# The order of transposes and linear pieces in an attention slot of a two-layer cross-attention decoder: one and one, or two and two

### Which function is being tuned?

```python
def attention(q, k, v, mask):                      # L0: self, then cross
    scores = jnp.einsum('bhqd,bhkd->bhqk', q, k) / jnp.sqrt(jnp.float32(HD))
    scores = scores * mask - 10000.0 * (1.0 - mask)
    probs = jax.nn.softmax(scores, axis=-1)
    return jnp.einsum('bhqk,bhkd->bhqd', probs, v)
...
x = hidden_states + attention(...) @ w_ao + b_ao   # q, k, v from layernorm(hidden_states)
x = x + attention(...) @ w_co + b_co               # q from layernorm(x), k and v from encoder_states
return x + gelu(layernorm(x) @ w1 + b1) @ w2 + b2
# L1: the same cross-attention with a mask of the keys, then an MLP
```

### What does the change do?

Within a slot, TensorE transposed an item, did a quarter of the linear job, and so on four times. Now it transposes items 0 and 1 one behind the other, does quarters 0 and 1, transposes items 2 and 3, and does quarters 2 and 3. A layer-norm tile that some slots transpose in the middle (`amid`) still stands between quarter 1 and item 2. The order of transposes among themselves, the two banks, and all other engines' programs are as before. `linear(u, s, quarter)` does the quarter of the slot's jobs; in a few slots there is no job.

```diff
                 scores(u, s)
                 if not (u in OPENS and s < 2):
                     values(quad - 2)
-                for g in range(G):
+                for g in (0, 2):
                     if not opening:
                         item_turn(G * (quad - 1) + g)
+                        item_turn(G * (quad - 1) + g + 1)
                     linear(u, s, g)
-                    if g == 1 and amid:
+                    linear(u, s, g + 1)
+                    if g == 0 and amid:
                         tile_turn(amid)
```

### What does the profiler show before the change?

The page is one execution under the profiler, slowest core; times in us unless marked ns, Lnnn a source line. Parts: engine busy times, 40 slices in busy tenths (PEclk is TensorE's granted clock), DMA queues, the critical chain, the costliest instruction groups (busy, mean ns, idle before and its releaser), DMA issues.

```text
span 2197.3 us, 43552 instructions
## 1 busy us (share of the span) xinstructions
PE 2104.5 (96%) x16769; PEld 1597.8 (73%) x16769; DVE 1272.6 (58%) x2401; ACT 1497.3 (68%) x3364; POOL 685.9 (31%) x633
## 2 busy tenths in 40 slices
PE   4999999989999999979999999999999989999999
PEld 3677677757767776758888887677777757888887
DVE  4888888887888888882323325454545453323322
ACT  4888888878888888883343325888888894424522
POOL 3322212152251405164342343140404152441420
PEclk9999999999999999989999999999999999999999
DMA  5001002021121102213222134010102022232121
GB/s 169 11 1 46 15 22 67 16 82 44 49 68 49 49 26 73 68 44 113 74 82 88 57 116 158 1 60 21 60 16 65 20 88 65 85 106 96 58 90 45
DMA packets 73716, 135.52 MB, mean 62 GB/s; under 512 B 8252, under 2 KB 8872, under 8 KB 73512
## 3 DMA queue, kind: packets, MB, share of 16 engines
q1 hardware_dynamic: 71784, 129.59, 18.3%
q10 hardware_dynamic: 1728, 3.15, 0.5%
HBM read 111.73 MB, written 20.97 MB: 60 GB/s over the span
## 4 chain that ended last, share of the span: by engine, by line
PE 82%; DVE 7%; ACT 5%; POOL 3%; issue 3%; DMA 0%; ACTq 0%; SPq 0%; POOLq 0%
PE psum L718 17%; PE psum L719 17%; PE psum L720 17%; PE psum L822 12%; PE psum L845 8%; PE psum L860 7%; DVE probs L989 3%; PE psum L814 2%; ACT xin L1149 2%; DVE probs L1011 2%; ACT probs L1180 1%; POOL xin L603 1%; ACT pT L1174 1%; PE psum L830 1%; DVE encT_lo L962 1%
## 5 line engine op out<-in xcount | busy, mean ns | idle before, releaser
L1180 ACT ACTIVATE probs<-probs,rowmin 128x512 f32<-128x512 f32 x768 | 551.2, 723 | 36.8 <-DVE rowmin L1011 34.0
L1174 ACT ACTIVATE pT<-psum 128x512 f32<-128x512 f32 x768 | 450.5, 595 | 131.5 <-PE psum L822 128.4
L822 PE MATMUL psum<-ident,probs 128*128 128x128 f32 x3072 | 471.3, 278 | 19.8 <-ACT pT L1174 16.4
L822 PEld LDWEIGHTS psum<-ident,probs 128*128 128x128 f32 x3072 | 365.0, 142 | 138.8 <-issue 60.9
L1011 DVE CUSTOM_DVE_ANT_0 probs<-probs,maskadd 128x512 f32<-128x512 f32 x512 | 378.7, 782 | 3.3
L989 DVE SCALAR_TENSOR_TENSOR probs<-psum,mask 128x2048 f32<-128x2048 f32 x128 | 293.1, 2290 | 140.6 <-PE psum L845 140.2
L1215 ACT ACTIVATE probs<-psum,vecs 128x512 f32<-128x512 f32 x128 | 88.9, 694 | 342.4 <-PE psum L720 342.4
L593 POOL TENSOR_TENSOR w_lo<-w_raw,w_hi 128x512 fp32r<-128x512 f32 x132 | 178.0, 1367 | 305.7 <-ACT w_hi L1206 295.0
L860 PEld LDWEIGHTS psum<-pT,v_sb 128*32 128x32 f32 x6144 | 158.5, 111 | 155.7 <-issue 85.5
L1038 DVE TENSOR_TENSOR hT_lo<-probs,hT_hi 128x512 fp32r<-128x512 f32 x128 | 94.6, 748 | 268.1 <-ACT hT_hi L1224 268.1
L979 DVE TENSOR_TENSOR res<-psum,res 128x512 f32<-128x512 f32 x112 | 77.1, 689 | 274.1 <-PE psum L720 273.7
(11 more groups left out here) (78 smaller groups left out, 3636.0 us busy)
## 6 DMA issues: line engine op xcount, KB each, us to landing
w_raw<-in_L_xattn_w SPq DMA_DIRECT2D x80, 256.0 KB, 3.0
resid<-res SPq DMA_DIRECT2D x64, 256.0 KB, 2.0
xin<-resid SPq DMA_DIRECT2D x64, 256.0 KB, 4.3
res<-resid SPq DMA_DIRECT2D x64, 256.0 KB, 3.9
w_raw<-in_L_xattn_proj_w SPq DMA_DIRECT2D x40, 256.0 KB, 2.8
w_raw<-in_L_xattn_fc_w SPq DMA_DIRECT2D x40, 256.0 KB, 4.1
xin<-in_ctx SPq DMA_DIRECT2D x32, 256.0 KB, 4.8
xin<-in_x SPq DMA_DIRECT2D x16, 256.0 KB, 4.4
```

The source lines that it names most:

```text
L822: end = nc.tensor.transpose(dst[:, kt * P:(kt + 1) * P], probs[:, n % PROBS, kt * P:(kt + 1) * P], ident[:, :])
L1174: nc.scalar.activation(pT[:, n % G, :, :].rearrange("p k q -> p (k q)"), psum[:, TRANS + e % 2, :], ACT.Copy)\
L1180: nc.scalar.activation(probs[:, n % PROBS, :], probs[:, n % PROBS, :], ACT.Exp, bias=rowmin[:, c:c + 1], scale=-1.0, accum_out=rowsum[:, c ...
```

### What were the times without the change?

| | |
|---|---|
| median of 3 runs (lowest to highest) | 2200.16 us (2199.08 to 2200.29) |
| the profiled execution: time, span | 2199.08 us, 2197.3 us |
| TensorE matmuls busy | 2104.5 us (96%) |
| ScalarE busy | 1497.3 us (68%) |
| VectorE busy | 1272.6 us (58%) |
| GpSimd busy | 685.9 us (31%) |
| chain of waits that ended last: TensorE, VectorE, ScalarE | 82%, 7%, 5% |
| granted TensorE clock | 0.991 |

### What happened to the run time?

New time over old: 1.0044, so close to no change.

The change made the kernel slower: 2208.25 us median (2207.25 to 2212.54) against 2199.62 us before, a ratio of 1.0044 (95% interval 1.0031 to 1.0057), or 8.6 us. The prediction was 2198.5 us and no measurable change.

The account below looks back on a forecast made before the run. TensorE was taken to bound the attention slots. A gain of 3.5 us and a loss of 2 us summed to -1.5 us, so 2198.5 us, no measurable change, with 8 chances in 10 between 2188 and 2208.

Parts of the forecast that it names:

- alternation costs nothing: TensorE in slots with job and items: a second item right behind the first saves 0.01 us a pair, about the rounding.
- The gain of 3.5 us: 174 slots with a job and items, two pairs each: 348 x 0.01 = 3.5 us gained.
- ordinary slots bring no new wait: Item 3 comes a linear quarter, 0.69 us, earlier, but so does the copy of item 1 it waits for.
- the size of the loss in the seven slots: Layer-norm tile right before item 2: item 3 loses a quarter's cover during staging; at most 4.8 us, estimated 2 us.
- The way to slower that the prediction named as the strongest: ScalarE late with copies: in a third of 174 slots item 3 waits 0.3 us openly, +17 us, 2216 us.

### Why was the prediction wrong?

**The main cause.** A slot handles four heads on 128 query rows, and 16 slots are a unit, the attention of one sequence. In seven slots (one in each of units 3 to 6 and 12 to 14) TensorE transposes a layer-norm tile in the middle of the slot. Item 3 (an item is one head's probabilities on 128 query rows) comes two transposes later and needs the same PSUM bank. It waits until ScalarE has staged the tile, that is, has applied scale and shift and moved it to SBUF (1.50 us). The change took a linear quarter (three matmuls, 0.69 us) out of that interval. The wait was already in the open at 0.56 us, so the quarter's whole length was added: 1.25 us in six of the slots, and 0.83 us in the seventh, where the clock was at half. With the new order in these seven slots alone the kernel took 2206.05 us, and with the old order put back in them alone 2197.54 us, against 2199.22 before and 2208.25 for the change. With the change kept, one quarter put back ahead of item 3 gave 2198.01 us, and the staging of the seven tiles cut to 0.60 us gave 2198.32 us.

**Right, but for the gain made of it: alternation costs nothing.** The prediction priced a second item right behind the first at 0.43 us and an item between linear pieces at 0.44 us. An ordinary slot took 6.76 us before and 6.77 after. The gain of 3.5 us that it made of 348 such differences of 0.01 us was rounding: slots 1 to 12 of the units compared differ by 0.07 us at most, in either direction, so this term should have been nothing.

**Right: ordinary slots bring no new wait.** It expected item 3 to come a quarter earlier in an ordinary slot, and ScalarE's copy of item 1, which it waits for there, as well. Items' waits for copies were 16.4 us before and 15.4 after.

**Wrong, the step that failed: the size of the loss in the seven slots.** The prediction saw it, bounded it by 7 x 0.69 = 4.8 us, and then took 2 us, as if part of the quarter had been slack. There was none. The waits of the kernel before held the row that says so: items' transposes waited for the staging 6 times, 3.3 us in sum, 0.56 us each. A transpose that already waits behind a quarter loses the whole quarter when it is taken away. In the slots that ran at full clock the cost is 0.68 to 0.71 us each, about 4.9 us in seven.

**Missed: what follows from the wait.** 4.9 us are not 8.6. Two more things lie in the same units, and the prediction had no term for either.

The first is a collision one slot later, in units 4 to 6, +0.34 to +0.6 us a unit and about 1.3 in sum (slots 14 and 15 and the next unit's first, with the new order in the seven slots alone). Timeline of GpSimd and VectorE in slot 14 of unit 5, before (L1011, L1013 after, is the row minima):

```profile
740.37 0.75 DVE L1031 SCALAR_TENSOR_TENSOR ctxT_lo<-ctx,vecs,ctxT_hi 128x512 fp32r<-128x512 f32 x1
740.46 1.81 POOL L624 TENSOR_TENSOR res<-res,obias 128x512 f32<-128x512 f32 x1
741.04 1.78 DVE L1011 CUSTOM_DVE_ANT_0 probs<-probs,maskadd 128x512 f32<-128x512 f32 x1
```

and after:

```profile
742.87 1.83 POOL L624 TENSOR_TENSOR res<-res,obias 128x512 f32<-128x512 f32 x1
743.49 1.77 DVE L1033 SCALAR_TENSOR_TENSOR ctxT_lo<-ctx,vecs,ctxT_hi 128x512 fp32r<-128x512 f32 x1
744.79 2.25 POOL L630 TENSOR_SCALAR maskadd<-mask 128x512 f32<-128x512 f32 x1
745.18 1.09 DVE L1013 CUSTOM_DVE_ANT_0 probs<-probs,maskadd 128x512 f32<-128x512 f32 x1
```

Before, VectorE was ahead of GpSimd by 0.09 us and took 0.75 us; the row minima behind it, next to GpSimd's add, took 1.78 us. After, TensorE's slot began 0.71 us later against GpSimd's work, GpSimd came first, and the same instruction took 1.77 us; the row minima then met a second instruction of GpSimd and took 1.09 us. So VectorE lost time to GpSimd in both orders: the two instructions lasted 2.45 us before (740.37 to 742.82) and 2.78 after (743.49 to 746.27), 0.33 us more. By as much the exponential and the copy behind them come later in the slot, and the values of slot 15 wait for that copy 0.51 us (0.11 before):

```profile
747.66 1.08 PE L860 MATMUL psum<-pT,v_sb 128*32 128x128 f32 x32 [0.51 <-ACT pT L1176]
```

The Trainium skill says of this ("SBUF — State Buffer", section "SBUF: two separate sides") that a VectorE instruction with two inputs in SBUF and a GpSimd instruction that reads SBUF share a pair of ports as an exclusive lock, and that whoever starts first holds it for the whole instruction. The trace agrees: both instructions read two SBUF tensors, and the one that began second ended late. VectorE's 1.77 us end 0.56 us after GpSimd's 1.83; GpSimd's add took 1.81 us when it began 0.09 us behind VectorE, and 1.30 us when it began 0.09 us ahead, in the trace with the staging cut to 0.60 us. That trace has the same longer slot 15 in these units (+1.25, +0.40 and +0.38 us), though its slot 13 is shorter than before by 0.2: it is the shift between the engines that brings it on, not the wait alone. With the old order or one quarter put back, slots 14 and 15 of these units differ from before by 0.05 us at most.

The second is the clock. Windows over unit 4's slot 13 in the changed kernel (window: length, TensorE busy, granted clock as a share of 2.4 GHz, DMA share, GB/s):

```profile
608.08:616.10 8.02, 5.92 (x66) 1.00 0.21 67
616.10:619.50 3.40, 3.40 (x14) 0.50 0.00 0
619.50:626.00 6.50, 6.50 (x68) 1.00 0.26 83
```

TensorE had sat idle 0.84 us for the tile's normalisation and then 1.25 us for its staging, with eight transposes between, and the clock went to 1.2 GHz for 3.4 us. In the other two places that show it, the two idle times were 1.17 to 1.19 us and 1.25 us. The linear matmuls behind then start 0.43 us apart instead of 0.23:

```profile
616.94 0.63 PE L719 MATMUL psum<-encT_lo,w_hi 128*128 128x512 f32 x1
617.37 0.63 PE L720 MATMUL psum<-encT_hi,w_lo 128*128 128x512 f32 x1
617.79 0.63 PE L718 MATMUL psum<-encT_hi,w_hi 128*128 128x512 f32 x1
```

Such a slot is longer by 2.13 us instead of 0.71, so the fall costs 1.4 us. Of the 12 slots in units 4 to 6 and 12 to 14 with a wait of 1.25 us (six in the changed kernel, six with the new order in the seven slots alone) three show it. Of the 24 with 0.34 to 0.56 us (the kernel before, the old order put back, one quarter put back, the staging cut) none does. That is a hint from a small sample. Unit 3 is left out of the count, since there the slot shows the half clock before the change too, beside an idle time of 2.28 us ahead of the tile.

**The sum.** 7 x 0.70 = 4.9, +1.3 for the collision, +1.4 or 2.8 for one or two falls of the clock: 7.6 to 9.0 us, against 8.6 measured. The first term is shown by the runs. The other two are read from one trace of each kernel, and their share of the median is an estimate. A lower clock alone is not the loss: at the same granted clock, 0.991, four executions of the kernel before spanned 2197.3 to 2201.9 us and four of the changed kernel 2205.5 to 2206.9. Nor does this share alone set the time, for with the staging cut, executions at 0.991 spanned 2195.4 to 2197.8 us.

**The way to slower that the prediction named as the strongest** was another one: ScalarE late with item copies in a third of all slots, 2216 us. Ordinary slots show nothing of the kind.

### What carries over to other kernels?

When a reorder takes work out of the interval between a transpose and the next user of its bank, look in the waits for that very pair: if it waits already, the cover that is taken away is lost in full, whatever the average says. Count rare forms of a loop body by themselves; here seven slots of 174 made the loss, and the reorder could have left them out. And where alternating two kinds of matmul costs no time in the trace (0.44 us against 0.43), grouping them has nothing to win.

### What did the runs show of the hardware that was not expected?

- Four 128x128 float32 transposes take 0.43 us of TensorE behind other transposes and 0.44 us between linear matmuls: changing between the two kinds of work costs 0.01 us at most.
- The granted clock fell to half for 3.4 us after two short idle times of TensorE, 0.84 to 1.19 us and then 1.25 us, with eight transposes between them, in three of 12 such places.
- A VectorE instruction of 0.75 us took 1.77 us when GpSimd's tensor-tensor add began 0.62 us ahead of it and not 0.09 us behind it. In the second case the VectorE instruction behind it took 1.78 us instead of 1.09, so that only 0.33 us separate the two orders.
